# Layer 1's dense weights turned by transfers through DRAM, its key one-hots kept in PSUM

### What is the reference?

```python
h = jnp.maximum(_layernorm(x, axis=-1), 0.0)
x = x + _L0_gnn_ref(h, edge_weight, src, dst, ...)

def _L0_gnn_ref(feat, w, src, dst, ...):
    neigh1 = _weighted_mean_agg(feat, w, src, dst, n)   # forward: m = ft[src] * w, summed by dst
    neigh2 = _weighted_mean_agg(feat, w, dst, src, n)   # backward: m = ft[dst] * w, summed by src
    ...                                                 # then a GRU cell over all nodes
```

### Which lines change?

The cell's matmul has its operands exchanged, so that a cell comes out as 98 partitions (keys) by 128. ScalarE copies four cells to one of eight slots of `X`. For each step a transfer writes them to DRAM (`turn_save`, 512-byte rows), and eight transfers for each batch read them back, turned, into a double-buffered `AT` of full size. TensorE's transposes and ScalarE's copies of `AT` are gone, and the backward matmuls of a batch run five steps later. The one-hot of the keys is written in f32 to PSUM, in two halves, in place of bf16 in SBUF, and multiplied from there. The indices of the next batch's gathers are loaded from step 5 of a batch on.

```diff
 TG = 3
+LATE = 5
+XR = 8
+QT_HALVES = 4
+QUARTERS = HALVES // QT_HALVES
+EIGHTHS = 2 * QUARTERS
+ESLOTS = P // EIGHTHS
...
+    turn_save = dram("turn_save", (2, HALF, KEYS, P), F32)
...
-                            last = v.tensor_scalar(slots[:, :, j, :], base[:, 0, :].rearrange("g (h c) -> g h c", h=2), float(j), None, ALU.add)
+                            last = v.tensor_scalar(slots[:, :, :, j], base[:, 0, :].rearrange("g (h c) -> g h c", h=2), float(j), None, ALU.add)
...
-                            v.tensor_scalar(rels[:, k, :, :], slots[:, k, :, :], low_f[:, k:k + 1], None, ALU.subtract).then_inc(rel_made, 1)
+                            v.tensor_scalar(rels[:, k, :, :], slots[:, k, :, :].rearrange("g c j -> g j c"), low_f[:, k:k + 1], None, ALU.subtract).then_inc(rel_made, 1)
...
-                            last = pe.transpose(ps_small[:, (2 + k) * LG:(3 + k) * LG], slots[:, k, :, :].rearrange("g j c -> g (j c)"), ident[0:LG, 0:LG])
+                            last = pe.transpose(ps_small[:, (2 + k) * LG:(3 + k) * LG], slots[:, k, :, :].rearrange("g c j -> g (c j)"), ident[0:LG, 0:LG])
...
             with ExitStack() as ctx:
-                A = sb("g_A", [P, 2, KEYS, HALF], F32, ctx)
-                AT = sb("g_AT", [P, 2, TG * P], F32, ctx)
-                koh = sb("g_koh", [P, 2, 2, KEYS, CQ], BF16, ctx)
+                X = sb("g_X", [P, XR, CQ * P], F32, ctx)
+                AT = sb("g_AT", [P, 2, BUCKETS * P], F32, ctx)
                 kw = sb("g_kw", [P, NOH0, CP, KEYS], F32, ctx)
                 loh = sb("g_loh", [P, NOH0, CP, P], F32, ctx)
-                number = sb("g_number", [P, KEYS, CQ], BF16, ctx)
+                number = sb("g_number", [P, KEYS], F32, ctx)
                 hrow = sb("g_hrow", [P, 2, D + 1], F32, ctx)
...
                 ps_cell = [ps(f"g_ps_cell{k}", ctx) for k in range(2)]
-                ps_turn = [ps(f"g_ps_turn{k}", ctx) for k in range(2)]
+                ps_koh = [ps(f"g_ps_koh{k}", ctx) for k in range(2)]
                 ps_rev = [ps(f"g_ps_rev{k}", ctx) for k in range(2)]
                 ps_run = [ps(f"g_ps_run{k}", ctx) for k in range(2)]
                 consts, koh_made, oh_ready, built, evacd = (sem(f"g_{k}") for k in ("consts", "koh_made", "oh_ready", "built", "evacd"))
-                turned, at_ready, rev_made, rev_added, applied = (sem(f"g_{k}") for k in ("turned", "at_ready", "rev_made", "rev_added", "applied"))
+                rev_made, rev_added = sem("g_rev_made"), sem("g_rev_added")
+                stored = [sem(f"g_stored{z}") for z in range(QUARTERS)]
+                turned = [sem(f"g_turned{b}") for b in range(2)]
...
-                    return [(-2, TGS - 2), (-2, TGS - 1)] if s == 0 else [(-1, s - 1)]
+                    if s < LATE:
+                        return [(-2, TGS - 2 - LATE + s)]
+                    return [(-2, TGS - 2), (-2, TGS - 1)] if s == LATE else [(-1, s - 1 - LATE)]
...
-                        def load(i, bb):
-                            n = 2 * i + bb
+                        def load_runs(n, bb):
+
                             if not (isinstance(n, int) and n < 2):
                                 sp.wait_ge(weighted, RPB * (n - 1))
+                                sp.nop(nofuse=True)
                             sp.dma_start(runs[:, bb, :, :], run_save[:, :, bass.ds(n * RD, RD)]).then_inc(runs_in[bb], 16)
 
-                        over_batches(sp, load)
+                        def store(n, bb, q):
+
+                            sp.wait_ge(evacd, HALVES * n + q + 3)
+                            sp.dma_start(turn_save[bb, CQ * q:CQ * (q + 1), :, :].rearrange("c k l -> k c l"),
+                                         X[0:KEYS, q % XR, :].rearrange("k (c l) -> k c l", c=CQ)).then_inc(stored[q // QT_HALVES], 16)
+
+                        def load_turned(m, b, y):
+
+                            sp.wait_ge(stored[y // 2], 16 * QT_HALVES * (m + 1))
+                            sp.nop(nofuse=True)
+                            sp.dma_start(AT[ESLOTS * y:ESLOTS * (y + 1), b, :],
+                                         turn_save[b, HALF // EIGHTHS * y:HALF // EIGHTHS * (y + 1), :, :].rearrange("c (j h) l -> (c j) (h l)", j=GRP)
+                                         ).then_inc(turned[b], 16)
+
+                        def body(i, bb):
+                            n = 2 * i + bb
+                            if known(n):
+                                if isinstance(n, int) and n == 0:
+                                    load_runs(n, bb)
+                                if known(n - 2):
+                                    sp.wait_ge(turned[bb], 16 * EIGHTHS * i)
+                                    sp.nop(nofuse=True)
+                            for q in range(HALVES):
+                                if known(n):
+                                    store(n, bb, q)
+                                if q in (1, 2) and known(n - 1):
+                                    load_turned(n - 1, 1 - bb, EIGHTHS - 3 + q)
+                                if known(n) and 9 <= q < 15:
+                                    if q == 9 and known(n - 2):
+                                        sp.wait_ge(rev_made, TGS * (n - 1))
+                                        sp.nop(nofuse=True)
+                                    load_turned(n, bb, q - 9)
+                                if q == 5 and known(n) and known(n + 1):
+                                    load_runs(n + 1, 1 - bb)
+
+                        over_bodies(sp, body)
+                        sp.wait_ge(runs_in[0], 16 * (NBATCH // 2 + 1))
...
-                        g.iota(number[:, :, :], [[1, KEYS], [0, CQ]], 1, 0, allow_small_or_imprecise_dtypes=True).then_inc(consts, 1)
+                        g.iota(number[:, :], [[1, GRP], [GRP, BUCKETS]], 1, 0, allow_small_or_imprecise_dtypes=True).then_inc(consts, 1)
...
                         def one_hots(c, b):
                             v.wait_ge(built, 2 * c + 2)
                             cells = bass.ds(c * CP, CP)
-                            v.tensor_tensor(koh[:, b % 2, :, :, :],
-                                            key_tab[:, cells].rearrange("p (u r) -> p u r", u=2).unsqueeze(2).to_broadcast([P, 2, KEYS, CQ]),
-                                            number[:, :, :].unsqueeze(1).to_broadcast([P, 2, KEYS, CQ]), ALU.is_equal).then_inc(koh_made, 1)
+                            if not (isinstance(c, int) and c == 0):
+                                v.wait_ge(oh_ready, c)
+                            for u in range(2):
+                                half = bass.ds(c * CP + u * CQ, CQ)
+                                v.tensor_tensor(ps_koh[u][:, 0:CQ * KEYS].rearrange("p (r k) -> p r k", r=CQ),
+                                                key_tab[:, half].unsqueeze(2).to_broadcast([P, CQ, KEYS]),
+                                                number[:, :].unsqueeze(1).to_broadcast([P, CQ, KEYS]), ALU.is_equal).then_inc(koh_made, 1)
                             v.tensor_tensor(loh[:, b % NOH0, :, :], lo_tab[:, cells].unsqueeze(2).to_broadcast([P, CP, P]),
                                             iota.unsqueeze(1).to_broadcast([P, CP, P]), ALU.is_equal)
-                            v.wait_ge(koh_made, c + 1)
-                            v.tensor_tensor(kw[:, b % NOH0, :, :].rearrange("p (u r) k -> p u r k", u=2),
-                                            koh[:, b % 2, :, :, :].rearrange("p u k r -> p u r k"),
-                                            w_tab[:, cells].rearrange("p (u r) -> p u r", u=2).unsqueeze(3).to_broadcast([P, 2, CQ, KEYS]),
-                                            ALU.mult).then_inc(oh_ready, 1)
+                            for u in range(2):
+                                half = bass.ds(c * CP + u * CQ, CQ)
+                                v.wait_ge(koh_made, 2 * c + u + 1)
+                                last = v.tensor_tensor(kw[:, b % NOH0, u * CQ:(u + 1) * CQ, :],
+                                                       ps_koh[u][:, 0:CQ * KEYS].rearrange("p (r k) -> p r k", r=CQ),
+                                                       w_tab[:, half].unsqueeze(2).to_broadcast([P, CQ, KEYS]), ALU.mult)
+                            last.then_inc(oh_ready, 1)
...
                             for q in range(HALVES):
                                 if known(n):
+                                    if q % QT_HALVES == 0:
+                                        z = q // QT_HALVES
+                                        if z >= 2:
+                                            s.wait_ge(stored[z - 2], 16 * QT_HALVES * (n + 1))
+                                        elif known(n - 1):
+                                            s.wait_ge(stored[z + 2], 16 * QT_HALVES * n)
                                     s.wait_ge(built, HALVES * n + q + 1 + 2 * NOH0)
-                                    if q == 0 and known(n - 2):
```

(40 more changed lines are left out.)

### Where does the old version spend its time?

How to read it: one execution, slowest core, us unless ns; L and a number is a source line. 1 busy time by engine, 2 the same in 40 slices (tenths; PEclk the granted TensorE clock), 3 DMA queues, 4 the chain that set the end, 5 groups by cost and what they waited for, 6 DMA issues and landing times. The chain is left out here.

```text
span 9469.4 us, 228933 instructions
## 1 busy us (share of the span) xinstructions
PE 8636.0 (91%) x58595; PEld 6933.1 (73%) x58596; DVE 5878.3 (62%) x12349; ACT 5794.4 (61%) x15455; POOL 5419.3 (57%) x5229
## 2 busy tenths in 40 slices
PE   5999999999998899999988888888886899999998
PEld 5999999999996677775656666666654666666666
DVE  7777777777776677761125555555554555555555
ACT  5888888888885544440016777777763555555555
POOL 6777877777773000000005777777771677777775
PEclk7999999999999999999999999999998999999999
DMA  4111111111111122225544444444440222222222
GB/s 129 46 45 44 44 44 44 44 44 44 44 44 48 69 109 115 115 95 191 191 139 144 118 118 118 118 118 118 118 113 31 77 73 73 73 73 73 73 73 69
DMA packets 463489, 819.24 MB, mean 87 GB/s; under 512 B 160571, under 2 KB 330611, under 8 KB 443635
## 3 DMA queue, kind: packets, MB, share of 16 engines
q0 software_dynamic: 193536, 455.41, 17.9%
q1 hardware_dynamic: 269810, 362.04, 11.0%
HBM read 668.94 MB, written 147.98 MB: 86 GB/s over the span
## 5 line engine op out<-in xcount | busy, mean ns | idle before, releaser
L1776 POOL DMA_INDIRECT x<-table,p_gidx x1632 | 1543.4, 946 | 2373.8 <-ACT p_gidx L1813 1941.6
L618 POOL DMA_INDIRECT g_G<-table,g_runs x1776 | 2134.4, 1202 | 547.1 <-issue 539.7
L2228 POOL DMA_INDIRECT c_G<-table,c_gidx x1632 | 1544.6, 946 | 505.2 <-issue 497.1
L757 PE MATMUL g_ps_cell<-g_kw,g_loh 128*128 128x98 f32 x9472 | 1222.9, 272 | 27.8 <-DVE g_kw L675 27.8
L757 PEld LDWEIGHTS g_ps_cell<-g_kw,g_loh 128*128 128x128 f32 x9472 | 1153.1, 192 | 28.2 <-DVE g_kw L675 28.2
L1866 PE MATMUL p_ps_sum<-x 128*96 128x256 f32 x3264 | 898.5, 398 | 232.2 <-DVE hid L1802 224.1
L768 PE MATMUL g_ps_rev<-g_hrow,g_AT 128*128 128x129 f32 x7252 | 1047.2, 281 | 66.1 <-ACT g_AT L734 66.1
L768 PEld LDWEIGHTS g_ps_rev<-g_hrow,g_AT 128*128 128x128 f32 x7252 | 903.6, 192 | 94.1 <-ACT g_AT L734 94.1
L1866 PEld LDWEIGHTS p_ps_sum<-x 128*96 128x96 f32 x3264 | 468.7, 163 | 648.0 <-ACT x L1831 274.1
L1802 DVE TENSOR_TENSOR hid<-hid,p_ps_sum 96x256 f32 x1632 | 678.0, 415 | 363.8 <-DVE hid L1802 360.5
L1338 ACT CAST a_A<-a_ps_cell 128x392 bf16<-128x392 f32 x1184 | 510.8, 492 | 542.2 <-PE a_ps_cell L1372 542.2
(11 more groups left out here) (345 smaller groups left out, 16648.8 us busy)
## 6 DMA issues: line engine op xcount, KB each, us to landing
adj_save<-a_A SPq DMA_DIRECT2D x74, 1568.0 KB, 5.1
a_A<-adj_save SPq DMA_DIRECT2D x74, 1568.0 KB, 6.6
c_ed<-in_edge_dram SPq DMA_DIRECT2D x1632, 25.0 KB
g_G<-table,g_runs POOLq DMA_INDIRECT x1776
p_lhs<-in_edge_dram SPq DMA_DIRECT2D x1632, 16.0 KB
x<-table,p_gidx POOLq DMA_INDIRECT x1632
c_G<-table,c_gidx POOLq DMA_INDIRECT x1632
table<-m_rows SPq DMA_DIRECT2D x17, 384.0 KB
```

The source lines that it names most:

```text
L618: g.indirect_dma_start(G[:, e % GR, q, 0:D], None, table, bass.IndirectOffsetOnAxis(ap=runs[:, n % 2, 0, RQ * e + q:RQ * e + q + 1], axis= ...
L757: last = pe.matmul(ps_cell[q % 2][:, r * KEYS:(r + 1) * KEYS], loh[:, b, cell, :], kw[:, b, cell, :], start=True, stop=True)
L1776: g.indirect_dma_start(G[:, H * b + q, :], None, table2, bass.IndirectOffsetOnAxis(ap=gidx[:, b, q:q + 1], axis=0)).then_inc(gathered[b], 16)
L2228: g.indirect_dma_start(G[:, H * b + q, :], None, table, bass.IndirectOffsetOnAxis(ap=gidx[:, b, q:q + 1], axis=0)).then_inc(gathered[b], 16)
```

### How long did it take before?

| | |
|---|---|
| time, median of 3 runs | 9473.34 us (9467.96 to 9475.78) |
| profiled execution | 9471.2 us, span 9469.4 us, mean granted clock 0.979 |
| busy over the span | TensorE 91%, weight loads 73%, VectorE 62%, ScalarE 61%, GpSimd 57% |
| busy in the 1100 us from 1400 to 2500 us (inside the changed stage) | TensorE 1077.34 us, weight loads 1051.28, VectorE 878.00, ScalarE 906.80, GpSimd 878.87; granted clock 1.00 |
| transfers there | DMA engines busy 0.18, 44 GB/s |
| first and last gather of the stage's forward sums | start at 124.5 and 2930.7 us |

### What happened to the run time?

New time over old: 1.1094, so slower.

The changed kernel takes 10503.23 us (median of 8 runs, 10481.64 to 10559.31) against 9473.55 us before: a ratio of 1.1094, 95% interval 1.1073 to 1.1115, so 1030 us slower. The profiled execution has a span of 10512.4 us and a mean granted clock of 0.924.

A forecast was written before the change was run, and what follows sets the result against it. TensorE and GpSimd bound the stage at 37.9 us a batch; with both relieved, VectorE becomes the limit. A batch of about 36.3 us, times 74, saves about 118 us, less 15 for the stage's ends: 9370 us, range 9260 to 9490.

The forecast's parts named there:

- TensorE and GpSimd both without slack: In the changed stage before the change, TensorE is busy almost throughout and GpSimd never waits; both fill 37.9 us a batch.
- TensorE 32 to 33 us a batch, ScalarE 27, VectorE the new limit at 36.2: Needs per batch after the change: TensorE loses 49 transposes, ScalarE one copy a step, VectorE rises from about 32.3 us.
- VectorE's added work: One-hot and multiply per eight cells become four 392-element operations, 1.85 against 1.36 us: 3.9 us more a batch.
- GpSimd, meant to need 31.5: Without gathers stretched by VectorE's multiply from bf16, GpSimd would need about 31.5 us a batch in place of 37.9.
- the 9370 of the computing terms: Forecast time: batch from 37.9 to about 36.3 us, times 74, about 118 us less, minus 15 us for the stage's ends.
- A gather is stretched by VectorE's multiply from bf16: On GpSimd, a gather takes 0.94 us alone but 1.72 us when VectorE's multiply from bf16 starts beside it.
- The transfers fit, at a share of 0.8: DMA engines: 6.4 MB more a batch, 222 GB/s in all; share 0.8 estimated from 44 GB/s at share 0.18.
- Transfers that fit cost no time: The added DMA transfers add no term to the forecast batch of about 36.3 us, though gathers may land later.
- The forecast's way to a slower kernel: 512-byte stores crowd 16 DMA engines, or VectorE's passes wait on each other: batch 38.6 us, about 9525 us; slower, chance 0.22.

### Why was the prediction wrong?

The main cause: the eight loads that bring a batch's weights back. Each writes 16 rows of 25088 bytes into 16 partitions, and a row runs at 10.4 GB/s on its engine. They take 19.2 us of all 16 DMA engines in each batch. With the same bytes laid over 128 partitions in rows of 3136, at 23.1 GB/s, they take 8.8, and the kernel goes from 10503.2 to 9588.8 us. (That kernel puts the weights in the wrong places; it shows the price, not a remedy.) Whether the number of partitions or the length of a row is the reason these runs don't part, as that edit changed both. The Trainium skill, "SBUF — State Buffer", section "Door 1: The DMA port swizzle", says that the rate depends on how many of 16 ports a transfer's partitions reach, and puts each four neighbours on one port; by that rule 16 neighbouring partitions reach 4 ports and 128 reach all, which agrees with the two rates in direction.

The whole sum, from measured times: the new order of the computation with the transfers cut to almost nothing, 9471 to 9364 (-107 us); whole stores, to 9410 (+46); loads in the better shape, to 9589 (+179); the loads as they are, to 10503 (+914). Even well-shaped transfers cost twice what the computation gains.

**TensorE and GpSimd both without slack.** Right. With the transfers tiny and the key one-hots kept in bf16, TensorE was busy only 864 of 1000 us and the time was that of before (9465.6 us), GpSimd never waiting.

**TensorE 32 to 33 us a batch, ScalarE 27, VectorE the new limit at 36.2.** Right for TensorE and ScalarE: with tiny transfers they are busy 32.3 and 26.3 us. VectorE's added work was right too, 3.6 us a batch (busy 30.2 before, 33.8 then) against 3.9, and it was the busiest. But with its short gaps it needed 34.6 us and not 36.2, and GpSimd, meant to need 31.5, needed 34.4. The batch took 36.6, the last 2 us being waits of one engine for another, which the sum had at next to nothing. That the time, 9363.8 us, lies so near the 9370 of the computing terms is in part luck.

**A gather is stretched by VectorE's multiply from bf16.** The size was right, its reason too narrow. In the trace before, a gather that started in a one-hot was stretched as well (at 2015.82 us: 1.24 us, in the keys' one-hot, with no multiply beside it; at 2003.36 us: 1.45 us, in the 1024-element one). With tiny transfers a gather took 1.22 us on average with the multiply reading SBUF and 1.10 with it reading PSUM, not 0.94: the one-hots still read two operands in SBUF. The Trainium skill, "GPSIMD Engine Reference", section "1. Specifications", names as the cases of contention VectorE instructions in a 2-port mode or with two SBUF inputs; the traces agree.

**The transfers fit, at a share of 0.8.** This is the step that failed. The share came out at 0.83, but of a batch of 51.7 us: 43 us of engine time, where the estimate meant 29 (0.8 of 36.3). It was taken from the gathers, 44 GB/s at share 0.18, for all 6.4 MB alike; scaled straight to 222 GB/s these numbers give 0.91, or 33 us, so 0.8 was too low even by its own source. The rest is shape. At the gathers' rate 3.2 MB would take about 13 us of engine time. The stores, 3.2 MB, took 12.2 us when no whole loads ran beside them and 15.0 when they did; the loads, the same bytes, took 19.2 us. A rate read off 128-partition gathers was applied to transfers into 16 partitions.

**Transfers that fit cost no time.** Also too kind. At a share of 0.69, with the better shape, a batch took 39.5 us against 36.6. The forecast's way to a slower kernel was that 512-byte stores crowd the engines and rows arrive late, which it priced at 9525 us. Turned tiles did arrive late. But the stores cost 46 us of the kernel's time, the loads most of the rest, and the 52 us that it allowed for were a twentieth of the loss.

How a batch came to be 13.8 us longer: 43 us of engine time cannot pass in 37.9, which alone is 5 us more a batch. The other 9 are times in which part of the DMA engines stood idle while the chain of transfers and engines waited for itself. Loads landed late and TensorE waited for `AT`, up to 4.6 us at a time; ScalarE waited up to 10.2 us for a store to free a slot of `X`; VectorE stood still for 148 us in 1000 before two of its instructions with nothing waited for; and TensorE came out of long stops at 1.2 GHz, its six matmuls 1.66 us in place of 0.83. A stop goes around the ring of engines, as one-hots and cells have two buffers each. Issuing the loads later removed most of VectorE's standstills and gave back only 181 us, with 43 us of engine time as before, so those standstills are not the main cause. Nor is the total of engine time the whole account: stores in rows of 2 KB took it from 43 to about 41 us, and the kernel became 126 us slower. How the 9 us divide among the waits stays open; that the shape of the loads sets most of both parts is what the 914 us show.

### What carries over to other kernels?

Price a transfer by its shape on the SBUF side, from a row of the same shape, not by its bytes: 3.2 MB cost 8.8 or 19.2 us of all DMA engines according to how many partitions and how long rows it had. When a transfer is to replace work of a saturated engine, measure it first with the bytes cut to almost nothing and all waits kept; that one run splits the gain of the new order (107 us here) from the price of the bytes. And look for a second engine without slack: freeing TensorE alone was worth nothing until GpSimd was freed too.

### What did the runs show that was not expected?

In the changed kernel VectorE stands still at two fixed places of its loop, without any release. "Issue" before the additions and multiplies in 1000 us was 9.2 us with tiny transfers, 37.0 with whole stores and tiny loads, 81.8 with the broad loads, 148.0 in the changed kernel and 178.8 with stores in rows of 2 KB. The DMA share alone does not set it: with the loads issued later the share was the highest, 0.88, and the standstills came to 25.7 us. The traces have a queue of instructions with packets of 8 KB, 50 of them in these 1000 us of the changed kernel. One starts inside each of its 18 standstills (at 1574.59 us inside the one of 8.31 us), and one inside each of the 11 of the kernel with later loads. In the changed kernel the loads' rows hold a quarter to 0.6 of the 16 engines during a standstill, which lasts 5.5 to 11.0 us; with later loads none of these rows moves then, and it lasts 2.2 to 2.6 us. That the engine waited for its own instructions, behind the data on the same DMA engines, would fit all this, but no run isolated it. That transfers started by different engines share the same DMA engines is what the Trainium skill says in "DMA: Bandwidth & Descriptors", section "Issuing engines are not separate DMA queues"; the gathers, which GpSimd starts, agree: a 4096-byte row of theirs took 251 ns on average before the change and 317 ns beside the loads and stores of the sync queue.

Larger store rows did not help: 2 KB in place of 512 bytes made the kernel 126 us slower, although the stores' engine time fell from 15.0 to 12.2 us a batch. A 512-byte row took 29 to 31 ns on average without the long loads and 38 ns with them.
